# Work ahead of the main loop in a new order, unused matmuls in TensorE's waits, normalisation steps last in each unit: a two-part transformer layer on 8 cores

**Trace summary.** How to read it: one execution, slowest core, us unless ns; L and a number is a source line. 1 busy time by engine, 2 the same in 40 slices (tenths; PEclk the granted TensorE clock), 3 DMA queues, 4 the chain that set the end, 5 groups by cost and what they waited for, 6 DMA issues and landing times.

```text
span 839.4 us, 21101 instructions; the slowest of 8 cores (812.7 to 839.4 us)
## 1 busy us (share of the span) xinstructions
PE 756.4 (90%) x8242; PEld 475.8 (57%) x8242; DVE 538.6 (64%) x1252; ACT 459.5 (55%) x940; POOL 385.2 (46%) x374
## 2 busy tenths in 40 slices
PE   1678799999999999999999998999998989999991
PEld 0343355445556555545554564555554579999990
DVE  6786955884777588677858867665644435434447
ACT  4333554654655576666757866665775552332233
POOL 5515824772865485477648646662333330000002
PEclk9989788888889999999999999999999999999997
DMA  8627156655465756647664663646575340300002
GB/s 261 216 56 212 48 151 178 188 149 167 117 185 156 202 132 174 214 115 234 187 204 143 187 207 109 180 117 169 169 226 145 114 140 14 127 2 2 3 2 100
DMA packets 74658, 119.71 MB, mean 143 GB/s; under 512 B 26176, under 2 KB 37440, under 8 KB 72512
## 3 DMA queue, kind: packets, MB, share of 16 engines
q1 hardware_dynamic: 68800, 110.50, 44.9%
q10 hardware_dynamic: 5760, 7.87, 3.7%
HBM read 75.28 MB, written 14.74 MB: 107 GB/s over the span
## 4 chain that ended last, share of the span: by engine, by line
PE 69%; DVE 12%; issue 6%; DMA 4%; ACT 3%; POOL 3%; SPq 2%; ACTq 1%; DVEq 0%; POOLq 0%
PE ps L812 52%; PE ps L967 6%; PE ps L949 4%; PE ps L922 3%; PE ps L916 2%; POOL xt L1327 1%; DVE xt L1484 1%; DVE piece_parts L1623 1%; DMA moments_dram<-token_moments 1%; PE ps L823 1%; DVE kstage L1503 1%; DMA v<-x_dram 1%; SPq L689 1%; ACT qs L1127 1%; POOL pt L1344 1%
## 5 line engine op out<-in xcount | busy, mean ns | idle before, releaser
L1344 POOL TENSOR_TENSOR pt<-p,pt 128x512 f16<-128x512 f32 (+7 forms) x256 | 202.6, 800 | 255.1 <-ACT p L1144 254.6
L812 PE MATMUL ps<-xn,w_in 128*128 128x512 f16 (+1 forms) x1152 | 225.1, 344 | 2.0 <-DVE xn L1424 1.8
L812 PE MATMUL ps<-w_in,xn 128*128 128x512 f16 x768 | 196.6, 397 | 0.1
L1141 ACT ACTIVATE pt<-ps,exp_scale 128x512 f16<-128x512 f32 (+7 forms) x256 | 128.1, 500 | 87.3 <-PE ps L951 81.7
L812 PEld LDWEIGHTS ps<-xn,w_in 128*128 128x128 f16 x1152 | 92.7, 102 | 81.1 <-issue 31.0
L1534 DVE CUSTOM_DVE_ANT_0 unmaxed<-ps,mask_q,mx_from 128x512 bf16<-128x512 f32 x128 | 93.9, 748 | 60.3 <-PE ps L922 58.1
L1144 ACT ACTIVATE p<-ps,exp_scale 128x512 f32<-128x512 f32 (+7 forms) x256 | 129.0, 504 | 0.0
L967 PEld LDWEIGHTS ps<-v,pt 128*128 128x128 f16 x2048 | 95.1, 99 | 50.9 <-issue 17.6
L812 PEld LDWEIGHTS ps<-w_in,xn 128*128 128x128 f16 x768 | 75.1, 100 | 81.5 <-issue 25.4
L967 PE MATMUL ps<-v,pt 128*128 128x65 f16 x2048 | 107.3, 196 | 1.3 <-ACT o_raw L1163 1.1
L1121 ACT ACTIVATE v<-ps 128x512 f16<-128x512 f32 x64 | 39.2, 612 | 84.6 <-PE ps L812 40.2
(11 more groups left out here) (141 smaller groups left out, 945.6 us busy)
## 6 DMA issues: line engine op xcount, KB each, us to landing
...
```

What stands on the lines that cost most here:

```text
L812: last = nc.tensor.matmul(out, lhs(x, e), rhs(y, e), start=start and e == 0 and k == 0, stop=stop and e == EC - 1 and k == len(PASSES) - 1 ...
L1141: nc.scalar.activation(pt_v[:, u, 0, :, u * OWN:NQ], bank, ACT.Exp, scale=exp_scale[:, 0:1])
L1344: nc.gpsimd.tensor_tensor(pt_v[:, u, 1, :, u * OWN:NQ], p32[:, count % 2, :, 0:NQ - u * OWN], pt_v[:, u, 0, :, u * OWN:NQ], ALU.subtract). ...
```

**Timings so far.**

| | us |
|---|---|
| median of 2 runs | 835.7 |
| the two runs | 830.96 and 840.43 |
| profiled execution, own time | 841.21 |
| its span (slowest core, 2) | 839.4 |
| spans of the 8 cores | 812.7 to 839.4 |

**Computes.**

```python
x = L0_attn_query                                        # (8, 1024, 512) float32
y = layernorm(x)
q, k, v = split(y @ in_proj.T)                           # 16 heads of 32
x = x + (causal_softmax(q @ k.T / sqrt(32)) @ v) @ out_proj.T
# second half: y = layernorm(x); a state c per token runs over the 8 sequences
for t in range(8):
    f, i = sigmoid(y[t] @ wf.T + c @ uf.T + bf), sigmoid(y[t] @ wi.T + c @ ui.T + bi)
    c = f * c + i * tanh(y[t] @ wc.T + c @ uc.T + bc)
out = x + tanh(y @ wo.T + c @ uo.T + bo)
```

**Patch.** Ahead of the loop the list is new. `keep_busy(count)` issues matmuls of 512 columns on a constant tile into a bank of the maxima, which nothing reads: 20, 33, 4 times 3, 8 and 4 times 3, in all 85. `shift_rows(1)` moves to GpSimd's start. `weight_split` becomes `weight_scale` (VectorE) and `weight_high` (ScalarE), placed apart; the first matrix is no longer scaled in place, and its low part moves from GpSimd to VectorE. `first_normalise` is gone: ScalarE subtracts the mean, then takes the scale into the pass that makes the high part; VectorE makes all 8 low parts, with the scale in the same instruction. Keys of group 1 and the weights' maxima get banks of their own. Queries come after the keys of group 1; the output matrix's maximum and scale move into the values tiles 2 to 4; group 0's maxima to tiles 4 to 6. The queries' stack goes out on ScalarE's queue in three parts, and SyncE sends the moments of batch 1 before it loads the third batch and the first pieces. In the main loop the normalisation steps stand after the unit's maxima, keys, values and tail, and the pieces' high parts in units 5 and 7 in place of 0 and 6, so the low parts in 6 and 0.

```diff
 STACK_DMAS = 3 * HG
-TOPS_AT, TOPS_SKIP, SPLITS_AT, SCALE_LATER = (1, 4, 7), ((1, 1), (2, 1)), (0, 6), 5
+TOPS_AT, TOPS_SKIP, SPLITS_AT, SCALE_LATER = (1, 4, 7), ((1, 1), (2, 1)), (5, 7), 5
 ROUNDS = ((0, 1), (1, 2), (2, 3), (3, 5))
-MADE_SELECT, MADE_FIRST, MADE_SHIFTS, MADE_ONES, MADE_ZEROS, MADE_ALL = 11, 12, (13, 15, 16), 14, 17, 18
+MADE_BUSY, MADE_SELECT, MADE_FIRST, MADE_SHIFTS, MADE_ONES, MADE_ZEROS, MADE_ALL = 9, 11, 12, (13, 14, 16), 15, 17, 18
 MAX_AT = {2: (0, 1), 3: (2,), 4: (3, 4), 5: (5,)}
-FIRST_MAX_AT = {2: (0, 1), 3: (2, 3), 4: (4, 5)}
+FIRST_MAX_AT = {4: (0, 1), 5: (2, 3), 6: (4, 5)}
 SIGMOID_HALF = (0.5, 0.5, 1.0)
...
@@ -81,7 +81,7 @@
 VALUES_AT = {3: ((0, 0),), 4: ((0, 1),), 5: ((1, 0),), 6: ((1, 1),)}
-STATS_AT, MOMENTS_OUT_AT, MOMENTS_IN_AT, CHUNKS_AT = (-9, -8, -1, 0), 2, 6, (12, 14, 20, 28)
+STATS_AT, MOMENTS_OUT_AT, MOMENTS_IN_AT, CHUNKS_AT = (-9, -8, -1, 0), 2, 6, (12, 14, 22, 28)
 LOAD_FIRST_AT, LOAD_AFTER = (2, 4), 6
 CHUNK_STAGES = ((0, "center"), (3, "scale"), (4, "chunk_high"), (5, "remainder"))
...
+            add("first_center", t)
+            add("first_high", t)
+    def first_turns(first, last):
+        for t in range(first, last):
+            add("first_turn", t)
+            add("keep_busy", 3)
+            add("first_copy", t)
     add("first_loads")
     add("constants")
-    def first_tiles(half, *stages):
-        for t in range(half * TT // 2, (half + 1) * TT // 2):
-            for stage in stages:
-                add(stage, t)
-    weights(0)
+    add("shift_rows", 1)
+    add("keep_busy", 20)
+    add("weight_tops", 0)
     add("token_stats", 0, 0)
+    add("weight_turn", 0)
+    add("keep_busy", 33)
+    add("weight_scale", 0)
+    add("weight_high", 0)
     add("token_stats", 0, 1)
     add("first_moments", 0)
     add("token_stats", 0, 2)
-    first_tiles(0, "first_normalise", "first_high")
-    first_tiles(0, "first_low")
     add("weight_low", 0)
+    first_split(0, 4)
+    add("first_low", 0)
+    add("first_low", 1)
     add("token_stats", 0, 3)
+    add("first_low", 2)
+    add("first_low", 3)
     add("first_moments", 1)
-    first_tiles(0, "first_turn", "first_copy")
-    first_tiles(1, "first_normalise", "first_high")
+    first_turns(0, 4)
+    add("weight_tops", 1)
+    first_split(4, 6)
     keys(0, 0)
-    first_tiles(1, "first_low")
+    add("first_low", 4)
+    add("weight_turn", 1)
+    add("weight_scale", 1)
+    first_split(6, 8)
+    for t in (5, 6, 7):
+        add("first_low", t)
     add("keys_low", 0, 0)
-    first_tiles(1, "first_turn", "first_copy")
+    add("keep_busy", 8)
+    first_turns(4, 8)
+    add("weight_high", 1)
     add("fill_ones", 0)
-    weights(1)
-    add("shift_rows", 1)
+    add("weight_tops", 2)
     keys(0, 1)
+    add("weight_turn", 2)
+    add("weight_scale", 2)
     add("keys_low", 0, 1)
+    add("second_chunks")
     add("weight_low", 1)
-    weights(2)
-    add("queries", 0)
-    add("weight_tops", 3)
-    add("queries_low", 0)
-    add("queries_stack", 0, 0)
-    add("queries_stack", 0, 1)
-    add("weight_turn", 3)
+    add("weight_high", 2)
+    add("weight_low", 2)
     add("masks")
-    add("second_loads")
-    add("weight_low", 2)
     add("shift_rows", 2)
     keys(1, 0)
     keys(1, 1)
+    add("queries", 0)
+    add("queries_low", 0)
+    add("first_queries_stack", 0)
     add("token_stats", 1, 0)
     add("token_stats", 1, 1)
-    add("keys_low", 1, 0)
     for t in range(TT):
         if t:
             add("values_low", 0, t - 1)
-        second_batch(t - TT)
         for part in range(2):
             add("values_in", 0, t, part)
-        if t == TT - 1:
-            add("max_rows", 0)
         if t == 0:
             add("token_stats", 1, 2)
+            add("first_queries_stack", 1)
+            add("keys_high", 1, 0)
+            add("keys_high", 1, 1)
+        if t == 1:
+            add("first_queries_stack", 2)
             add("token_stats", 1, 3)
             add("token_moments", 1)
             add("moments_out", 1)
             add("moments_in", 1)
+            add("keys_low", 1, 0)
             add("keys_low", 1, 1)
             add("fill_probabilities")
+            add("third_tokens")
+            add("first_pieces")
+        if t == 2:
+            add("weight_tops", 3)
         if t == 3:
-            add("weight_split", 3)
+            add("weight_turn", 3)
+        if t == 4:
+            add("weight_scale", 3)
+            add("weight_high", 3)
             add("weight_low", 3)
         for k in FIRST_MAX_AT.get(t, ()):
             add("max_chunk", 0, k)
         if t == 6:
             add("max_parts", 0)
+        second_batch(t - TT)
+        if t == TT - 1:
+            add("max_rows", 0)
     add("values_low", 0, TT - 1)
     later = normalisation()
...
                     add(stage, b - 1)
                     if stage in STORES:
                         a_unit_later(n, u, STORES[stage], b - 1)
+            if n == 0:
+                second_batch(u)
+            for step in later.get(unit_index(n, u), ()):
+                add(*step)
+                if step[0] == "token_moments":
+                    a_unit_later(n, u, "moments_out", step[1])
             if u >= LAG:
                 add("values", n, u - LAG)
             elif n:
...
-                                         for stage, *at in TIMELINE) if key in USE]
+                                         for stage, *at in TIMELINE) if key in USE and not out_of_turn(key)]
+def out_of_turn(key):
+    return key[0] == "weight_turn" or key[:2] == ("keys", 1)
 HELD_BY = bank_order()
 TAKEN = {key: index for index, key in enumerate(HELD_BY)}
-TAKEN_BY_USE = [TAKEN[key] for key in USE]
+FILLED_BY = list(USE)
...
         out_done, out_stored = slots("out_done"), sem("out_stored")
         def bank_of(use):
-            return WORK + TAKEN_BY_USE[use] % WORK_BANKS
+            key = FILLED_BY[use]
+            if not out_of_turn(key):
+                return WORK + TAKEN[key] % WORK_BANKS
+            return PVB if key[0] == "weight_turn" else SCB + key[2]
         def work(use):
...
-            return i in (0, 3)
+            return i == 3
         def shared(b):
...
-            def second_loads():
+            def second_chunks():
                 sp.wait_ge(w_done, 2)
                 load_chunk(1, 2)
                 load_chunk(1, 3)
+            def third_tokens():
                 load_tokens(2, 0)
                 load_tokens(2, 1)
...
         def _(pe):
             def take(use):
-                taken = TAKEN_BY_USE[use]
+                key = FILLED_BY[use]
+                if out_of_turn(key):
+                    if key[0] == "weight_turn" and key[1]:
+                        pe.wait_ge(w_all, key[1])
+                    return
+                taken = TAKEN[key]
                 if taken < WORK_BANKS:
                     return
                 stage, *at = HELD_BY[taken - WORK_BANKS]
-                if stage == "weight_turn":
-                    pe.wait_ge(w_all, at[0] + 1)
...
+            def keep_busy(count):
+                pe.wait_ge(made, MADE_BUSY)
+                for _ in range(count):
+                    nc.tensor.matmul(ps[:, MAXB, :], identb[:, :], identb[:, :].unsqueeze(1).broadcast_to([P, EC, P]),
+                                     start=True, stop=True)
             def first_turn(t):
...
                     pe.wait_ge(made, MADE_FIRST)
+                    pe.wait_ge(k_done, 4)
                 else:
                     pe.wait_ge(exp_done, unit_index(n, 0) - 1)
...
                     pe.wait_ge(masks_made, 2)
+                    pe.wait_ge(k_done, 4)
                 if n < K_SLOTS and u == 0:
                     pe.wait_ge(made, MADE_SHIFTS[n])
...
                 for i in range(ROUNDS[r][0], min(ROUNDS[r][1], 4)):
                     if by_gpsimd(i):
                         nc.scalar.activation(w_raw[i], w_raw[i], ACT.Copy, scale=scale[:, i:i + 1]).then_inc(w_in_place, 1)
-                        act.wait_ge(w_in_place, i // 3 + 1)
+                        act.wait_ge(w_in_place, 1)
                         nc.scalar.activation(w_parts[i][:, 0], w_raw[i], ACT.Copy).then_inc(w_high, 1)
...
+            def first_center(t):
+                act.wait_ge(moments_done, t // (TT // 2) + 1)
+                nc.scalar.activation(xs_first[:, t], xs_first[:, t], ACT.Identity, bias=minus_mean[:, t:t + 1]
+                                     ).then_inc(first_centered, 1)
             def first_high_(t):
-                act.wait_ge(first_normed, t + 1)
-                nc.scalar.activation(first_parts[:, t, 0], xs_first[:, t], ACT.Copy).then_inc(first_high, 1)
+                act.wait_ge(first_centered, t + 1)
+                nc.scalar.activation(first_parts[:, t, 0], xs_first[:, t], ACT.Copy, scale=token_moments[:, 1, t:t + 1]
+                                     ).then_inc(first_high, 1)
...
             def keys(n, half, part):
-                if part == 0:
-                    return
```

(30 more changed lines are left out.)

43 lines of the change are left out of this document (19 added, 24 removed).

**Effect.** Run time went down by 2.2%.

| | changed kernel | kernel before, beside it |
|---|---|---|
| first timing: median of the slowest core | 819.4 us (11 executions) | 841.4 us (10) |
| ratio, 95% interval | 0.978 [0.971, 0.986] | |
| second timing (`after_again`, chip C below) | 818.1 us (6) | 829.1 us (20) |
| ratio, 95% interval | 0.987 [0.985, 0.989] | |

The forecast was 816.7 us. The changed kernel takes the same in both timings; the kernel before doesn't, and that is half of the story. The first interval holds 2% and the second lies short of it: the gain is 1 to 3%, and it is not clear that it reaches 2%. (In 2 of the first 12 executions of the changed kernel all four cores of one die had a mean granted clock of 0.81 and took 903 to 910 us; the ratios leave out such slow executions, of either kernel, so they are not the quotients of the medians beside them.)

A forecast was written before the change was run, and what follows sets the result against it. The prediction took VectorE to bound the stretch ahead of the loop and mostly TensorE's pace the rest: 835.7 less 14 ahead of the loop and 5 in it gives 816.7 us. Its 8 in 10 range was 805 to 829.

The forecast's parts named there:

- What bounds the kernel: Whole kernel: VectorE bounds the stretch from 81 to 103 us, then mostly TensorE's pace; the change leaves the low clock alone.
- Up to the first keys: From the start to the first key matmuls: they start at 22.8 us where it was 27.07, 4.3 us earlier.
- The unused matmuls: Ahead of the first keys: they bring TensorE to 2.4 GHz, so twelve keys take 2.6 us in place of 5.04.
- The rival without them: Ahead of the loop: unused matmuls don't bring 2.4 GHz, first transposes some 7 us late, 828.7 us in all; chance 0.06.
- Up to the values; the output matrix's turn: Ahead of the loop: values start at 43.2 us, not 58.37; TensorE then waits some 1.7 us for the output matrix's maximum.
- To the release: From values to TensorE's start after group 1's first maxima: centring at 67.2 us, TensorE let go at 84.9, not 99.31.
- 14 us: Ahead of the loop: total gain by the time TensorE is let go, bounds 9 and 19 us.
- All after it is mostly TensorE's own pace.: After TensorE is let go at 99.31 us: TensorE sets the pace, busy for 373.5 of 390 us in the main loop.
- In the loop, 5 us: Main loop: 1 to 2 us off VectorE at four or so of five waits, 5 us taken; bounds 10.0 and minus 7.
- The rival of a new wait by late normalisation: Main loop: remainders at a unit's end hold values back 1.2 us in six batches, 7 in all, 828.7 us; chance 0.07.
- a sign that the prediction had named for being wrong: Main loop: new waits for `xn` would show the prediction wrong; no size given.
- The clock rival: Main loop: the low granted clock holds on more than 127 us longer, kernel slower, 875 us if to 650; chance 0.05.

The follow-up runs named there:

- after_again: The changed kernel timed once more without an edit, on chip C: 818.1 us, 0.987 of the kernel before.
- no_unused: The changed kernel without its 85 unused matmuls: 820.4 us, 0.984 of the kernel before.
- loop_back: The changed kernel with its edits of the main loop undone (normalisation steps again ahead of the maxima, two tables as before): 820.6 us median.
- three_edits: The changed kernel with normalisation early in the first four groups, maxima's rows ahead of chunk 0's high part, output matrix's turn one values tile later: 813.9 us.
- maxima_first: The changed kernel with max_rows exchanged with the second batch's steps in the last values unit: 819.2 us.
- before_again: The kernel before timed once more, without an edit: 840.1 us median.

**Why the prediction was right and wrong, step by step.**

- **What bounds the kernel.** Right: VectorE up to the release, 21.4 of 22 us as before. The sentence that the change can't give or take the low clock did not hold on chip A: 40 low pairs in 92 with the old layout, 4 in 48 with the new one (`no_unused`, `loop_back`). What in the new layout does it stays open; it is not the unused matmuls, since `no_unused` has no low pair either. The time of before held some 12 us of it: 841 for the slowest core where low pairs come in nearly every execution, 829 and 831 on chips C and B. The forecast's total, 2.7 us off, is thus right by luck, by a term that it did not have: at full clock the change brings 10.4 us, not 19. (Its base, 835.7, was a median of two; by the 841.4 of ten, 19 less is 822.4.)
- **Up to the first keys.** 23.93 for 22.8. The first weight landed at 7.85 in place of 7.17, and the ScalarE pass was mis-sized: 0.56 us was a third of three plain copies back to back. A single one took 0.63 us in before, and one with a scale or bias for each partition takes 0.72 in the changed kernel (one row of each), 1.36 us a tile for 1.25.

```profile
18.15 0.63 ACT L1077 ACTIVATE v<-pt 128x512 f16<-128x512 f32 x1 [0.54 <-DVE pt L1412]
```

```profile
16.49 0.72 ACT L1135 ACTIVATE v<-pt,token_moments 128x512 f16<-128x512 f32 x1
```

  The Trainium skill, "ScalarE: Activation LUTs", section "What ACT_TABLE_LOAD costs", gives 93 ns for each operand that is a pointer to a value for each partition; the trace agrees, 0.72 against 0.63.
- **The unused matmuls.** Right in kind, and nearly in size: the 20 end at 10.67 for 9.8, the 33 at 17.86 for 17.3, and twelve keys take 2.75 for 2.6 where `no_unused` has 5.1. The rival without them had the first transposes 7 us late and 7 us lost; it is 4.5 at the release and 3.5 at the end.
- **Up to the values; the output matrix's turn.** 44.61 for 43.2; a wait of 1.66 for 1.7, free by `three_edits`.
- **To the release.** The moments take 2.7 us to memory (before 9.5) and 7.0 back, and land at 63.9 for 62; they hold nobody, as forecast, and the centring starts at 68.11 for 67.2.

```profile
68.11 1.36 DVE L1531 TENSOR_TENSOR xt<-xt,moments 128x1024 f32<-128x1024 f32 x1
```

  The release is at 86.17 (85.7 on the mean) for 84.9. The wait for ScalarE's `qs` was not seen; `maxima_first` shows that it cost nothing. 14 us was reckoned from core 2's 99.31; the mean of before is 98.7, and the gain 13.0. Of these the unused matmuls bring 4.5 (`no_unused`); how the other moves ahead of the loop share the rest, no run shows apart.
- **"All after it is mostly TensorE's own pace."** This step failed. With the loop as before (`loop_back` against `before_again`) the lead is 12.9 us at the release, 13.1 at the first projection and 9.3 at the end: behind 190 us longer waits take the rest, on the mean of the cores 21.9 us from 190 to 650 where `before_again` has 18.2. From 190 to 420 it is `mx_late`, 7.8 against 4.8; from 420 on `mx_late` is shorter, 3.2 against 5.0, and ScalarE's `qs` longer, 4.1 against 1.8.
- **In the loop, 5 us.** This term failed: 1.4 in the changed kernel (812.6 to 811.2), minus 0.8 in the old one. I had followed VectorE alone. The waits for `mx_late`, which it had falling to 3 to 6 us, stayed at 10.5. Of the moved steps, `load_chunk` fell behind the keys' stack on SyncE and `moments_in` behind the queries' stack; GpSimd, held by their landings, made `pt` and `xn` late (3 to 5.5 us by the first projection). That all of these come from the two loads is read from the traces; what a run shows is that the place of the steps in the first four groups costs it. The rival of a new wait by late normalisation was right in kind: TensorE waits 1.0 to 2.0 us for `xn` on every core, a sign that the prediction had named for being wrong. It was wrong in its extent and reason, one batch and not six, and late loads rather than the remainders' place; that 7 us is near 3 to 5.5 is luck. What made the rest whole, 5.9 us by two numbers in tables, the prediction had put at nothing.
- **The clock rival** did not come: the three low pairs of the changed kernel outside whole dies took 828.7 us, 17.5 over its full-clock cores; those of before on chip A are 16.0 over theirs. How long the low stretch was no trace of the changed kernel shows, since no core of one is low.
